# Two neighbour sums of a graph network: which operand is stationary

**Profiler page.** How to read it: one execution, slowest core, us unless ns; L and a number is a source line. 1 busy time by engine, 2 the same in 40 slices (tenths; PEclk the granted TensorE clock), 3 DMA queues, 4 the chain that set the end, 5 groups by cost and what they waited for, 6 DMA issues and landing times. The chain is left out here.

```text
span 4538.0 us, 66509 instructions
## 1 busy us (share of the span) xinstructions
PE 3504.7 (77%) x15250; PEld 2359.9 (52%) x15251; DVE 2490.1 (55%) x4834; ACT 987.4 (22%) x1781; POOL 1141.1 (25%) x1223
## 2 busy tenths in 40 slices
PE   3898888885667775699579949999694796796796
PEld 2344444442555554566235546777594554496554
DVE  6789899897444454455643353333436544533543
ACT  0012233333001110122122212222241121242121
POOL 0000000002888883033000003333000364000364
PEclk8899888886787887699899969999895898897898
DMA  1211232334444443611255461111594233396233
GB/s 66 88 44 58 87 105 97 116 116 154 103 101 101 100 98 94 246 31 30 66 191 182 140 267 33 33 32 29 200 315 170 53 55 74 112 325 244 53 55 69
DMA packets 331313, 514.34 MB, mean 113 GB/s; under 512 B 55324, under 2 KB 279648, under 8 KB 322240
## 3 DMA queue, kind: packets, MB, share of 16 engines
q1 hardware_dynamic: 241600, 408.03, 26.0%
q0 software_dynamic: 89600, 104.92, 11.9%
HBM read 357.98 MB, written 160.83 MB: 114 GB/s over the span
## 5 line engine op out<-in xcount | busy, mean ns | idle before, releaser
L713 PE MATMUL cnt_p<-cnt_hot_src,cnt_hot_dst 125*128 x3136 | 630.6, 364 | 4.1 <-DVE cnt_hot_src L816 3.8
L1263 POOL DMA_INDIRECT att_got<-feat,edges_src_i x400 | 527.2, 1318 | 133.0 <-issue 114.5
L2039 PE MATMUL blk_y<-ffn_w,blk_hidT 128*128 x2304 | 536.5, 382 | 22.9 <-DVE blk_hidT L2126 20.2
L2018 PE MATMUL blk_h<-ffn_w,blk_xT 128*128 x1152 | 537.0, 601 | 1.0 <-issue 1.0
L2039 PEld LDWEIGHTS blk_y<-ffn_w,blk_hidT 128*128 128x128 f32 x2304 | 433.9, 190 | 184.7 <-issue 134.5
L1974 POOL COPY blk_gcol<-gidx 128x1 int32 (+1 forms) x200 | 140.7, 704 | 1414.6 <-POOLq L66 1408.2
L713 PEld LDWEIGHTS cnt_p<-cnt_hot_src,cnt_hot_dst 125*128 x3136 | 296.1, 100 | 340.1 <-issue 41.5
L816 DVE TENSOR_SCALAR cnt_hot_src<-cnt_nodes,edges_src_col 125x3200 f16 x448 | 469.0, 1047 | 0.0
L1995 POOL DMA_INDIRECT xres<-blk_y,blk_scol x200 | 323.1, 1616 | 570.4 <-DVE blk_y L2136 268.9
L1291 PE MATMUL att_ag<-att_msg,att_hot 125*128 125x260 f32 x992 | 336.1, 497 | 162.8 <-DVE att_hot L1398 148.9
L2111 DVE TENSOR_TENSOR blk_hid<-blk_h,blk_b 128x512 f32<-128x512 f32 x288 | 196.0, 689 | 296.6 <-PE blk_h L2018 266.7
(11 more groups left out here) (342 smaller groups left out, 4752.6 us busy)
## 6 DMA issues: line engine op xcount, KB each, us to landing
agg_block<-adj SPq DMA_DIRECT2D x50, 832.0 KB, 4.4
adjT<-cnt_counts SPq DMA_DIRECT2D x25, 1600.0 KB, 5.5
adj<-cnt_strip SPq DMA_DIRECT2D x25, 1600.0 KB, 10.5
agg_block<-adj SPq DMA_DIRECT2D x50, 768.0 KB, 4.2
ffn_w<-in_L_w SPq DMA_DIRECT2D x32, 1024.0 KB, 23.9
agg_block<-adjT SPq DMA_DIRECT2D x25, 832.0 KB, 4.3
agg_feat<-feat SPq DMA_DIRECT2D x150, 128.0 KB, 4.5
agg_block<-adjT SPq DMA_DIRECT2D x25, 768.0 KB, 4.1
```

What stands on the lines that cost most here:

```text
L713: ins = e.matmul(ps[b][0:P, 0:n], hot_dst[:, at, :].rearrange("p a d -> p (a d)"), hot_src[:, at, 4 * b * P:4 * b * P + n].rearrange("p a ...
L1263: e.indirect_dma_start(got[:, k, i, :], None, K.feat, bass.IndirectOffsetOnAxis(ap=K.src_i[:, t:t + 1], axis=0)).then_inc(gathered[k], 16)
L2018: ins = e.matmul(h_ps[f][:, :], xT[:, s, h, :], w1[:, bass.ds(x_, 1), h, f * 512:(f + 1) * 512].rearrange("p a f -> p (a f)"), start=h == ...
L2039: ins = e.matmul(y_ps[s][:, 0:D], hidT[:, s, c, :], w2[:, bass.ds(x_, 1), c, :].rearrange("p a f -> p (a f)"), start=c == 0, stop=c == FC - 1)
```

**Starting point.**

| what | value |
|---|---|
| time, median of 3 runs | 4537.86 us (4537.51 to 4546.52) |
| the profiled execution's own time | 4539.74 us |
| its span in the profile | 4538.0 us |
| mean granted TensorE clock, share of full speed | 0.865 |
| TensorE busy over the span | 3504.7 us (77%) |
| VectorE busy | 2490.1 us (55%) |
| ScalarE busy | 987.4 us (22%) |
| matmuls of both sums, upper parts, 800 | 280.1 us, 350 ns each |
| the same, lower parts, 800 | 278.5 us, 348 ns each |
| DMA share in the first pass of layer 2 (3256 to 3335 us) | 0.99, at 352 GB/s |
| DMA share in its second pass (3342 to 3422 us) | 0.77, at 271 GB/s |

**Task.**

```python
# layer 2 (layer 3 also adds every node to itself, with the degrees counted so)
x = h @ W.T + b
x = norm * x
agg = jax.ops.segment_sum(x[src], dst, num_segments=N)
return agg * norm
# and in the network
x = x + layer(_layernorm(x))
```

**Patch.** Layers 2 and 3 call a new function. It keeps all features in SBUF, split once into an upper and a lower part that lie side by side (512 columns). For each tile of 128 destinations it loads one strip of counts, 3200 sources by 128 destinations, into one of three buffers; ScalarE rounds the strip. TensorE then runs 25 matmuls with 128x128 counts as the stationary operand and 512 feature columns as the moving one, into one PSUM bank. VectorE adds the two halves of the bank to x. The strip is read from the same matrix in pieces of 128 numbers. Layer 1 still uses aggregate.

```diff
     aggregate(K, 1, HALVES, K.adjT, 128, lambda p: 0, "sigmoid")
 
 
+def gather_sum(K, layer, scale):
+    nc = K.nc
+    F32R = mybir.dt.float32r
+    with Phase(nc, f"agg{layer}") as ph:
+        feat = ph.sb("feat", [P, T, D])
+        top12 = ph.sb("top12", [P, 2, U, D])
+        parts = ph.sb("parts", [P, T, 2, D], F32R)
+        strip = ph.sb("strip", [P, 3, T, P])
+        counts = ph.sb("counts", [P, 3, T, P], F32R)
+        x = ph.sb("x", [P, T, D])
+        half = ph.sb("half", [P, U, D])
+        zero = ph.sb("zero", [P, D])
+        ps = [ph.ps(f"p{i}") for i in range(3)]
+        feat_in = [ph.sem(f"feat_in{g}") for g in range(G)]
+        strip_in = [ph.sem(f"strip_in{k}") for k in range(U)]
+        x_in, stored, zeroed = ph.sem("x_in"), ph.sem("stored"), ph.sem("zeroed")
+        masked, upper_made, lower_made, summed, halved, x_made, tick, rounded = (
+            ph.sem(n) for n in ("masked", "upper_made", "lower_made", "summed", "halved", "x_made", "tick", "rounded"))
+        strips = K.adj.rearrange("(t p) d -> p t d", p=P)
+        def late(v, n):
+            return not isinstance(v, int) or v >= n
+        def piece(g):
+            return slice(g * U, (g + 1) * U)
+        with nc.Block() as block:
+            @block.sync
+            def _(e):
+                def load_strip(g, k):
+                    j = g * U + k
+                    if late(j, 3):
+                        e.wait_ge(summed, j - BACK[k] + 1)
+                        e.sem_inc(tick, 1)
+                    e.dma_start(strip[:, SLOT[k], :, :], strips[:, :, bass.ds(j * P, P)]).then_inc(strip_in[k], 16)
+                def store(g):
+                    e.wait_ge(x_made, U * (g + 1))
+                    e.sem_inc(tick, 1)
+                    e.dma_start(tiles_of(K.xres[0:NP, :])[:, bass.ds(g * U, U), :], x[:, bass.ds(g * U, U), :]).then_inc(stored, 16)
+                for g in range(G):
+                    e.dma_start(feat[:, piece(g), :], tiles_of(K.feat)[:, piece(g), 0:D]).then_inc(feat_in[g], 16)
+                    if g == 0:
+                        load_strip(0, 0)
+                e.dma_start(x[:], tiles_of(K.xres[0:NP, :])).then_inc(x_in, 16)
+                def body(g):
+                    for k in range(U):
+                        if not (isinstance(g, int) and g == 0 and k == 0):
+                            load_strip(g, k)
+                        if k == 3 and late(g, 1):
+                            store(g - 1)
+                turns(e, body)
+                store(G - 1)
+                e.wait_ge(stored, 16 * G)
+            @block.tensor
+            def _(e):
+                exact = e.value_load(K.exact[0:1, 0:1], min_val=0, max_val=1)
+                e.wait_ge(zeroed, 1)
+                def ready(g, k, t):
+                    if t == 0:
+                        e.wait_ge(strip_in[k], 16 * g + 16)
+                        e.wait_ge(rounded, g * U + k + 1)
+                        if late(g * U + k, 3):
+                            e.wait_ge(x_made, g * U + k - BACK[k] + 1)
+                    if isinstance(g, int) and g == 0 and k == 0 and t % U == 0:
+                        e.wait_ge(upper_made, t // U + 1)
+                        e.wait_ge(lower_made, t // U + 1)
+                def split_body(g):
+                    for k in range(U):
+                        for t in range(T):
+                            ready(g, k, t)
+                            ins = e.matmul(ps[SLOT[k]][:, 0:2 * D], counts[:, SLOT[k], t, :], parts[:, t, :, :].rearrange("p s d -> p (s d)"), start=t == 0, stop=t == T - 1)
+                        ins.then_inc(summed, 1)
+                def body(g):
+                    for k in range(U):
+                        for t in range(T):
+                            ready(g, k, t)
+                            e.matmul(ps[SLOT[k]][:, 0:D], strip[:, SLOT[k], t, :], feat[:, t, :], start=t == 0, stop=t == T - 1)
+                        e.matmul(ps[SLOT[k]][:, D:2 * D], zero[:, 0:P], zero[:], start=True, stop=True).then_inc(summed, 1)
+                with e.If(exact > 0):
+                    turns(e, split_body)
+                with e.Else():
+                    turns(e, body)
+            @block.scalar
+            def _(e):
+                for g in range(G):
+                    e.wait_ge(masked, g + 1)
+                    e.copy(parts[:, piece(g), 0, :], top12[:, g % 2, :, :]).then_inc(upper_made, 1)
+                def body(g):
+                    for k in range(U):
+                        j = g * U + k
+                        e.wait_ge(strip_in[k], 16 * g + 16)
+                        if late(j, 3):
+                            e.wait_ge(summed, j - BACK[k] + 1)
+                        e.copy(counts[:, SLOT[k], :, :], strip[:, SLOT[k], :, :]).then_inc(rounded, 1)
+                turns(e, body)
+            @block.vector
+            def _(e):
+                e.memset(zero[:], 0.0).then_inc(zeroed, 1)
+                for g in range(G):
+                    e.wait_ge(feat_in[g], 16)
+                    if g >= 2:
+                        e.wait_ge(upper_made, g - 1)
+                        e.wait_ge(lower_made, g - 1)
+                    e.tensor_scalar(top12[:, g % 2, :, :].bitcast(I32), feat[:, piece(g), :].bitcast(I32), -4096, None, ALU.bitwise_and).then_inc(masked, 1)
+                    e.wait_ge(masked, g + 1)
+                    e.tensor_tensor(parts[:, piece(g), 1, :], feat[:, piece(g), :], top12[:, g % 2, :, :], ALU.subtract).then_inc(lower_made, 1)
+                e.wait_ge(x_in, 16)
+                def body(g):
+                    for k in range(U):
+                        j = g * U + k
+                        e.wait_ge(summed, j + 1)
+                        xt = x[:, bass.ds(j, 1), :].rearrange("p a d -> p (a d)")
+                        by = 1.0 if scale is None else scale[:, bass.ds(j, 1)]
+                        e.scalar_tensor_tensor(out=half[:, k, :], in0=ps[SLOT[k]][:, D:2 * D], scalar=by, in1=xt, op0=ALU.mult, op1=ALU.add).then_inc(halved, 1)
+                        e.wait_ge(halved, j + 1)
+                        e.scalar_tensor_tensor(out=xt, in0=ps[SLOT[k]][:, 0:D], scalar=by, in1=half[:, k, :], op0=ALU.mult, op1=ALU.add).then_inc(x_made, 1)
+                turns(e, body)
 def gather_norm(K):
-    aggregate(K, 2, HALVES, K.adj, 128, lambda p: 0, scale=K.norm)
+    gather_sum(K, 2, K.norm)
 
 
 def gather_gcn(K):
-    aggregate(K, 3, HALVES, K.adj, 128, lambda p: 0, scale=K.norm_self)
-
+    gather_sum(K, 3, K.norm_self)
 
 
 CAPACITY = -(-5 * N // (4 * EXPERTS))
```

**Predicted.** TensorE was taken to set the period, narrowly: 34 us start, 24 x 5.8 = 139, 3 for stores, 5 at the end, 181 us per sum against some 184. That is 6 us less in all: 4532 us, range 4510 to 4572.

**Outcome.** Slower: a run takes 1.0% more time than it did.

The changed kernel takes 4585.78 us (median of 4 runs, 4583.54 to 4586.19), against 4537.68 us of the kernel before in the same runs. The ratio is 1.0101, with a 95% interval of 1.0084 to 1.0119: it became slower by 48 us, where 6 us less had been forecast.

What follows compares the result with a forecast made beforehand.

Steps and rivals of the forecast that it cites:

- The step that failed: In each sum, three buffers cover landing, rounding and summing: 16.3 us in three periods, 5.4 each, so TensorE narrowly sets the period.
- What TensorE needs for one strip: In each sum, a 512-column matmul takes 0.231 us, scaled by columns, so a strip of 25 about 5.8 us.
- the start: Before strip 1 of each sum, features, x and two strips, 9.8 MB, must come first; it starts at about 34 us.
- the end: After the strips of each sum, 5 us for the last two additions and the last store.
- The landing: Loading one strip of counts into its buffer: 5.4 us of transfer and about 2 of latency.
- The two rates of the forecast: For strip transfer: about 297 GB/s as the counting stage writes strips, against 369 for long rows; 5.3 to 5.5 us a strip.
- The way to the other side: Strip reads slower than writes, say 6.8 us each: DMA sets the period, 24 us lost per sum, 4580 us; slower: chance 0.30.
- The gain that was forecast: In the two sums of layers 2 and 3: 3 us less per sum, 6 in all.

**Why the prediction was wrong.**

The two sums took 205.2 and 205.4 us instead of 184.7 and 185.3, where 181 had been forecast for each. The main cause of the loss is the order in which the changed kernel uses its three buffers for strips (a strip is the counts of one tile of 128 destinations, 1.64 MB). The table for strips in groups of five is 0, 1, 2, 0, 1 and starts again with every group. So strip 5 takes the buffer of strip 3, strip 6 that of strip 4, while the third buffer is used once in five strips. The load of the first strip of a group can start only when the strip two before it is summed. From its issue to the first matmul 10.7 us pass, with 7.4 us to land, 2.87 us to be rounded and some waits, and TensorE has one strip of 5.67 us to work on meanwhile. It stops for 4.3 to 5.5 us once in five strips and starts again at half clock (granted clock 0.50). The second load that waits for the strip two before, that of strip 6, costs no second stop: strip 4 was summed at 3306.6, ahead of the stop, and strip 6 was rounded at 3316.9, while strip 5 ran until 3320.5. With the order changed (strip j in buffer j mod 3, and x stored three tiles at a time to fit) the kernel took 4524.9 us instead of 4585.8, and 12.4 us less than the 4537.2 us of the kernel before.

- **The step that failed** is the sentence that three buffers cover landing, rounding and summing, 16.3 us in three periods, 5.4 us each, so that TensorE sets the period. It took three buffers for three strips of time. The table of waits, 2, 2, 5, 3, 3 strips back, stood in the code and was not read into the sum: for two of five strips the distance is two. With two periods the forecast's own 16.3 us are 8.2 us each, more than a strip of 5.8. The measured durations give the stop: 10.7 us from issue to the first matmul, less 5.67, is 5.0 us. The 24 strips behind the first one, forecast at 139 us and 3 for stores, took 166.4 us.
- **The clock had no term.** The four strips after a stop took 8.4, 9.0, 7.8 and 7.3 us instead of 5.67, 9.8 us together. With the stops of 19.5 us this is 29.3 of the 30.4 us by which 24 strips (166.4 us) exceed 24 x 5.67 = 136.1.
- **What TensorE needs for one strip was right**: 5.67 us a strip, forecast as 5.8 from the 416-column matmuls of before. So was the start: strip 1 began 33.5 us after the first issue (3250.16 to 3283.66), forecast 34, and so was the end: 5.2 us from the last matmuls' first addition (3450.10) to the next stage's load, forecast 5.
- **The landing came out right by luck.** 7.4 us were forecast as 5.4 of transfer and 2 of latency. At the 348 GB/s of the trace 1.64 MB take an estimated 4.7 us, which leaves 2.7. The two rates of the forecast, 297 GB/s for writing strips in the counting stage and 369 for long rows, stand in none of the rows read from the trace before the change: these give 291 GB/s for the strips and 358 for a stretch that holds some of both.
- **The way to the other side had the time right and the reason wrong, which is luck.** It gave 4580 us if reading pieces of 512 bytes were slow, with the DMA engines setting the period. The pieces came at 348 GB/s, faster than they had been written. With the strips read in rows of 12,800 bytes, at 435 GB/s, the kernel still took 4573.3 us: 36 of the 48 us of loss are left. In that run the stores of x were issued in 0.41 us instead of some 3.7, and TensorE's stops stayed, at 3.7 to 4.4 us; so neither the pieces nor the stores are the main cause.
- **The gain that was forecast exists.** With the buffers in turn the two sums last 176.9 and 174.0 us, from the first load to the first load of the next stage, against 184.7 and 185.3 us before; 3 us less per sum had been forecast. Together this is 19.1 us, and the spans of the two profiled executions differ by as much. The medians differ by 12.4 us. A small part of the gain is the way x is stored there: from the issue of the last store, of one tile, to the next stage's load 3.2 us pass in the first sum, against 4.2 us in the changed kernel, where it has five tiles.

**What to carry to other kernels.**

Where a loop is unrolled by a number that the count of buffers does not divide, read how many strips back each load waits, one by one; the shortest distance decides, not the count of buffers. Compare that distance in time with landing plus every step between landing and use. A stop of a few microseconds on TensorE costs more than its length: here the strip after it lost another 1.7 to 3.3 us at half clock.

**What the runs showed of the hardware.**

- In windows of 2 us reads in pieces of 512 bytes moved 348 GB/s and rows of 12,800 bytes 435 GB/s, while writing such pieces had moved 291 GB/s in the stage that counts the edges. The Trainium skill, page "DMA: Bandwidth & Descriptors", Specifications, gives 512 bytes as the least transfer for full rate; these runs show a rate a fifth lower at that size.
- The queue held some issues back. Of the changed kernel's timeline, a load and the store of x issued right behind it:

```profile
3357.47 0.37 SPq L1674 DMA_DIRECT2D agg_strip<-adj  x1
3358.23 3.73 SPq L1679 DMA_DIRECT2D xres<-agg_x  x1
3363.03 0.37 SPq L1674 DMA_DIRECT2D agg_strip<-adj  x1
```

The first issue takes 0.37 us, the second 3.73. The next load was due only when the next strip was summed, 5.67 us after the last, so this cost nothing here. Behind a load in rows of 12,800 bytes the same store took 0.41 us to issue: the hold was there only where the load ahead came in 3200 pieces.
